# Spare matmuls on TensorE beside the row-maximum products, in an attention and Fourier block

### What is the reference?

```python
# x: (2, 2048, 256) float32
xn = layernorm(x)
q = rope((xn @ wq).reshape(2, 2048, 16, 16))
k = rope((xn @ wk).reshape(2, 2048, 4, 16));  v = (xn @ wv).reshape(2, 2048, 4, 16)
k, v = repeat over 4 groups, to 16 heads
scores = einsum('bshd,bthd->bhst', q, k) / 4          # causal mask to -inf
o = einsum('bhst,bthd->bshd', softmax(scores), v).reshape(2, 2048, 256) @ wo
y = real(ifft(fft(xn) @ (w_freq_real + 1j * w_freq_imag))) + bias
return x + o + y
```

### Which lines change?

The warm-up has 62 products instead of 44. In the first step two spare products, 128 columns wide, follow the second half of each row-maximum use, into psO. In each step that begins a chunk, and in all steps of the fifth chunk (the first of the second batch), two spare products follow each row-maximum use that lies between the step's own last use and its first scores; they go to the bank of the ring that the next job will fill. In the last step one spare product follows each of the 60 calls of scores, into the first bank of psA.

```diff
-    WARM = 44
+    WARM = 62
+    SPARE = 2
...
+    ring_job = {}
+    for k, job in reversed(list(enumerate(PE_ORDER))):
+        ring_job[k] = ring_job.get(k + 1) if job[0] in ("a", "pv", "e") else ((("s",) + job[1:]) if job[0] == "b" else job)
+    SPARE_AT = {}
+    for n in range(KV, STEPS):
+        if n % KV == 0 or n // KV % NJ == 0:
+            first = PE_ORDER.index(("b", BEGIN[n], 0))
+            for k in range(PE_ORDER.index(("a", LAST_USE[n], 1)), first):
+                if PE_ORDER[k][0] == "a" and PE_ORDER[k][2] == 1:
+                    SPARE_AT[k] = ring_job[k]
...
+            def half_of(job):
+                return HALF * (job[2] % 2) if job[0] == "s" else 0
+
+            def spare(bank, v, lo, count):
+                _, n, m, (heads, i, q) = SEQ_A[v]
+                for _ in range(count):
+                    mm(bank, q_st[lo:lo + ROWS, n % (2 * KV), 0, 0:P], k_st[lo:lo + ROWS, slot_of(n // KV - n // KV % NJ + q), n % KV, :], start=True, stop=True)
...
                 if o == 0:
                     last.then_inc(S["a_full"], 1)
+                    if n == 0:
+                        spare(psO[:, :], v, 0, SPARE)
...
                 last.then_inc(S["bank_full"], 1)
+                if n == STEPS - 1:
+                    spare(psA[:, 0, :], LAST_USE[n], 0, 1)
...
-            for job in PE_ORDER:
+            for at, job in enumerate(PE_ORDER):
...
                 elif job[0] == "a":
                     a_use(job[1], job[2])
+                    if at in SPARE_AT:
+                        spare(bank_of(SPARE_AT[at]), job[1], half_of(SPARE_AT[at]), SPARE)
```

### Where does the old version spend its time?

One profiled execution on the slowest core, in us unless ns is written; L12 is line 12 of the kernel. 1 busy time (PEld: TensorE's weight loads), 2 busy tenths in 40 slices (PEclk: granted clock), 3 DMA queues, 4 the chain that ended last, 5 costly groups with the idle time before them and its releaser, 6 DMA issues.

```text
span 1092.9 us, 17590 instructions
## 1 busy us (share of the span) xinstructions
PE 1014.0 (93%) x6792; PEld 503.0 (46%) x6792; DVE 741.8 (68%) x893; ACT 654.0 (60%) x1305; POOL 320.0 (29%) x346
## 2 busy tenths in 40 slices
PE   8588999999999989999999999998999989999886
PEld 6354545445444434533444545544544434444324
DVE  6766576676768887678860466768678887788300
ACT  3215436762767746667776456663577746677771
POOL 6565551174182000182001166153110000100001
PEclk9677559998999989999999799997999979999997
DMA  7636151103400024100005116204300000000000
GB/s 236 118 76 79 40 72 27 30 12 92 75 30 21 2 33 55 40 24 28 1 4 71 27 40 104 43 11 87 50 11 2 2 1 1 22 1 2 1 1 19
DMA packets 35539, 43.46 MB, mean 40 GB/s; under 512 B 9216, under 2 KB 21120, under 8 KB 35456
## 3 DMA queue, kind: packets, MB, share of 16 engines
q1 hardware_dynamic: 35456, 42.35, 20.1%
HBM read 27.13 MB, written 14.68 MB: 38 GB/s over the span
## 4 chain that ended last, share of the span: by engine, by line
PE 76%; ACT 8%; DVE 6%; issue 5%; DMA 2%; SPq 2%; POOL 0%; POOLq 0%; ACTq 0%; DVEq 0%
PE psO L1250 26%; PE psS L1236 17%; PE psA L1189 17%; ACT prob_sb L905 6%; PE psS L1166 4%; DVE pmax L1028 3%; PE psS L1221 3%; PE psS L1223 2%; PE psA L1194 2%; PE psS L1173 1%; DMA q_st<-parts_scratch 1%; PE psA L1204 1%; PE psO L1265 1%; DVE pmax L1026 1%; ACT oraw_sb L914 1%
## 5 line engine op out<-in xcount | busy, mean ns | idle before, releaser
L905 ACT ACTIVATE prob_sb<-psS 128x512 f32<-128x512 f32 (+2 forms) x1152 | 578.6, 581 | 259.4 <-PE psS L1236 256.3
L1028 DVE TENSOR_REDUCE pmax<-psA 128x2 f32<-128x1024 f32 x384 | 458.6, 1220 | 130.2 <-PE psA L1189 128.8
L1236 PE MATMUL psS<-q_st,k_st 50*128 50x512 f32 (+3 forms) x1280 | 419.8, 440 | 16.2 <-ACT prob_sb L905 13.8
L1189 PE MATMUL psA<-k_st,q_st 48*128 48x512 f32 (+3 forms) x1280 | 368.5, 444 | 22.2 <-DVE pmax L1028 12.5
L1250 PE MATMUL psO<-prob_sb,v_sb 128*32 128x512 f32 (+3 forms) x2560 | 317.4, 571 | 13.9 <-ACT prob_sb L905 10.3
L1189 PEld LDWEIGHTS psA<-k_st,q_st 48*128 48x128 f32 x1280 | 180.8, 201 | 244.2 <-DVE pmax L1028 101.7
L1236 PEld LDWEIGHTS psS<-q_st,k_st 50*128 50x128 f32 x1280 | 206.0, 196 | 139.9 <-ACT prob_sb L905 124.9
L1026 DVE TENSOR_REDUCE pmax<-psA 128x4 f32<-128x512 f32 (+2 forms) x192 | 198.6, 1043 | 88.5 <-PE psA L1194 86.7
L787 POOL TENSOR_SCALAR_AFFINE_SELECT prob_sb<-prob_sb 128x512 f32<-128x512 f32 x128 | 81.4, 637 | 589.1 <-ACT prob_sb L905 588.6
L1250 PEld LDWEIGHTS psO<-prob_sb,v_sb 128*32 128x32 f32 x2560 | 52.7, 111 | 102.3 <-issue 43.9
L1194 PE MATMUL psA<-mask_r,mask_l 64*128 64x64 bf16 (+1 forms) x768 | 81.6, 217 | 0.0
(11 more groups left out here) (86 smaller groups left out, 517.0 us busy)
## 6 DMA issues: line engine op xcount, KB each, us to landing
q_st<-parts_scratch SPq DMA_DIRECT2D x48, 256.0 KB, 10.9
parts_scratch<-parts SPq DMA_DIRECT2D x64, 128.0 KB
k_st<-parts_scratch SPq DMA_DIRECT2D x48, 128.0 KB, 4.3
q_st<-spartT SPq DMA_DIRECT2D x256, 2.0 KB
out<-x_sb SPq DMA_DIRECT2D x16, 256.0 KB, 2.2
x_sb<-in_L_attn_x SPq DMA_DIRECT2D x7, 512.0 KB, 4.1
oraw_sb<-in_L_attn_x SPq DMA_DIRECT2D x1, 2048.0 KB, 12.1
parts_scratch<-parts SPq DMA_DIRECT2D x32, 64.0 KB
```

Source lines behind the costliest of these rows:

```text
L905: nc.scalar.activation(prob[:, g % DEEP, r0:r0 + hp, s0:CH], psS[:, bank % RING, 0:hp * w].rearrange("p (h s) -> p h s", h=hp), ACT.Exp).t ...
L1028: nc.vector.reduce_max(pmax[:, heads[0]:heads[0] + 3:2, i, q], psA[:, two:two + 2, :], AX.X).then_inc(S["a_free"], 1)
L1189: last = mm(bank[:, k * w:(k + 1) * w], q_st[lo:lo + ROWS, n % (2 * KV), heads[o * per + k] % 2, i * P:(i + 1) * P], k_st[lo:lo + ROWS, sl ...
L1236: last = mm(bank[:, h * w:(h + 1) * w], k_st[lo:lo + FULL, key_slot(n, tile), kv, tile % CT * P:(tile % CT + 1) * P], q_st[lo:lo + FULL, n ...
```

### How fast was the old version?

| | |
|---|---|
| time, median of 2 runs | 1102.1 us (1096.96 to 1107.24) |
| profiled execution, its own time | 1094.82 us |
| its span | 1092.9 us |
| mean granted TensorE clock | 0.918 |
| TensorE matmul busy | 1014.0 us, 93% |
| VectorE busy | 741.8 us, 68% |
| ScalarE busy | 654.0 us, 60% |
| GpSimd busy | 320.0 us, 29% |

### Did it help?

The kernel now needs 2.0% more time.

The changed kernel takes 1129.24 us (median of 11 runs, 1120.93 to 1139.17) against 1107.05 us before (10 runs, 1096.96 to 1111.73): ratio 1.0204, 95% interval 1.0161 to 1.0246. It is about 22 us slower; whether that is more or less than 2%, the interval leaves open. Ratios here leave out executions more than 1.5% above a kernel's fastest, so that a ratio can lie nearer to 1 than two medians do.

The account below looks back on a forecast made before the run. TensorE was taken to bound the kernel, busy 93% of the span, with its clock at times halved. 1102 - 14 (clock dips) + 4 (warm-up) + 2 (last step) = 1094 us, range 1079 to 1109.

Parts of the forecast that it names:

- the spares at the chunk starts: Chunk starts: two spares after each maximum product fill part of TensorE's waits for VectorE; 14 us off.
- the size of a spare: Chunk starts: some 1,500 columns of spares in about 10 us; last step: up to 0.1 us per spare.
- six uses: Chunk start: six maximum products, each followed by two spares, were assumed to fall into about 10 us.
- The gain of 14 us from the clock: Later chunk starts and the end: about 29 us lost to slow clock, about half of the dips to go, 14 us off.
- Half of the dips: Falls of the granted clock at later chunk starts and the end, each some 7 us of clock short; about half go.
- The warm-up: Opening: 18 more products of two instructions each, 0.105 us per instruction, add 3.8 us on the path.
- The last step: Last step: 60 spares at up to 0.1 us, 2 us of the 6 lasting; the tail's gain is counted in the dips.
- The strongest way to the other side: Whole kernel: spares too thin to hold the clock anywhere, only their time and the longer warm-up remain; 1108 us.

Follow-up runs that it names:

- the kernel with the longer opening alone: The kernel before with a warm-up of 62 and the 12 spare products of the first step, nothing else; 1110.18 us, ratio 1.0109.

### Why was the prediction wrong?

The forecast was 1094 us, most likely no change beyond 2%, with a range up to 1109. The kernel took 1129 us, 22 us slower than the 1107 us before.

**The main cause.** 158 spare products, put behind the row-maximum products at the starts of chunks and around the fifth chunk, take TensorE's time on the path. It is not a loss of clock: the traces have 180.9 us at half clock against 179.1, while TensorE is busy 49.2 us longer. With the 158 alone the kernel took 1136.02 us against 1097.65, ratio 1.0353. Ahead of the fifth chunk, in a stretch that both kernels run wholly at full clock, 38 of them make TensorE busy 8.16 us longer, and the stretch 8.0 us longer (80.8 to 88.8 us). That is 0.215 us each, with nothing hidden. With the 58 spares around the fifth chunk left out, the other 100 alone took 1119.44 us, 16.6 us less than all 158; with all 158 cut to a quarter of their columns the ratio was 1.0193, and with only the waits for a free bank of PSUM that they need, 1.0063. Part of these single ratios is the clock, which fell for longer in the last step of each of these kernels; the stretch at full clock is the clean measure.

**The step that failed: the spares at the chunk starts were put at no cost.** They were to fill waits for VectorE, and the sum has a gain of 14 us for them and no term for their time. Where TensorE had work behind them they cost all of it (8.0 us for 38). At the other chunk starts about half: the 100 there take some 30 us of TensorE by an estimate, and with them alone the last step began 15.0 us later than before.

**With it failed the size of a spare.** It was read as 128 columns and, in the last step, 0.1 us or less. In `mm(out, stationary, moving)` the 128 columns belong to the stationary operand; the moving one is a whole row of 512 keys. The trace has 48x512 for every one of the 230, 0.215 us at full clock and about double at half clock.

**The step that was missing: where they stand.** The prediction reckoned six uses (row-maximum products with spares behind them) at a chunk's start, in TensorE's waits; the trace has seven to nine there, and 19 ahead of the fifth chunk. The rule puts spares between a step's last row-maximum product and its first scores. Ahead of the longest chunks that is a wait in part. Ahead of the fifth chunk, whose steps are short, it is a stretch of some 30 us in which TensorE works through the scores of the chunk before; TensorE was busy 95% of it. The prediction did not name this place, and its loss was the largest: 7.8 us in the two steps ahead of the chunk, and 10.5 us in the chunk's four steps.

**The gain of 14 us from the clock did not come.** Half of the dips were to go. The time at half clock is 179.1 us before and 180.9 us after. One dip of 6.8 us, at the third chunk's start, went; those at the fourth and the eighth went from 10.2 to 20.5 us and from 13.7 to 20.5 us, that in the fifth from 13.7 to 17.1 us, and one of 6.8 us came up at 705 us, while two smaller changes went the other way (17.1 to 13.7 us, 3.4 to 0). Ahead of the last step the half clock grew by 13.7 us; in it, where other spares stand, 11.8 us went. Spares of 512 columns did not hold the clock at the chunk starts.

**The warm-up.** 3.8 us were forecast; the transposes behind it start 3.9 us later (17.42 against 13.57 us), and step 0 3.5 us later. This term was right for its own place. What the prediction left out is the effect further on: with the longer warm-up and the first step's 12 spares alone the kernel took 12.5 us more than before, since its last step also ran slower (74.2 against 64.2 us in the traces).

**The last step had the wrong sign.** 2 us were to be lost by its 60 spares, and their gain was counted only for the tail. With them alone the kernel is faster: 1095.26 against 1100.92 us, ratio 0.9927. In this step VectorE has no more maxima, ScalarE's exponentials and TensorE's products wait for each other in short turns, and the clock may fall in the middle of it. In one trace each, five other kernels without these spares spent 41 to 56 us of 73 to 78 us there at half clock, and the kernel before 15.2 of 64.2. With the spares it was 1.5 of 60.8 us, and 3.4 of 62.5 in the whole change. So this part gave back some of what the 158 cost: the whole change (1.0204) is faster than the 158 alone (1.0353).

**The strongest way to the other side** was told with the right sign and half of the mechanism, spares that only cost time, at 1108 us. Its size failed with the width of a spare and the missing fifth chunk.

**What stays open.** What the parts cost alone does not add up to the whole (38.4, 12.5 and -5.7 us against 22), since each of them also moves where the clock falls later. The traces show where it fell, one execution for each kernel. Of the other executions only the mean clock is known: 0.896 to 0.914 in 26 of the kernel before, against 0.918 in its trace, so that its last step may often have run slower than the 64.2 us shown. How the loss divides between the spares' own time, the waits for a bank and the clock is shown only in the stretch at full clock (8.0 us with the products, 1.4 us with the waits alone).

### What carries over to other kernels?

A spare matmul is free only where TensorE then waits for another engine anyway, and a place chosen for its waits can still hide only half of it, as here: price it from its moving operand (0.215 us for 512 columns here), and look at the busy share of the very stretch that the placement rule selects, not of the wait that the rule has in mind. The same product was worth -0.7% where TensorE and ScalarE took short turns (60 of them) and +3.5% between row maxima (158 of them), so try such places one by one. Filling waits paid here only in the last step, and whether a dip was filled is read from the granted clock, not from the busy share.

### What did the runs show of the hardware?

The clock fell without any long wait. In the kernel with the longer opening alone, at the beginning of the last step:

```profile
1030.00:1034.00 4.00, 3.84 (x28) 1.42 (x25) 0.00 (x0) 3.05 (x6) 0.24 (x1) 1.00 0.02 3
1034.00:1038.00 4.00, 3.10 (x16) 0.90 (x14) 0.00 (x0) 3.12 (x7) 0.00 (x0) 1.00 0.00 0
1038.00:1042.00 4.00, 3.18 (x12) 0.73 (x11) 0.00 (x0) 2.14 (x6) 0.00 (x0) 0.58 0.00 0
1042.00:1046.00 4.00, 3.99 (x13) 1.34 (x13) 0.00 (x0) 2.42 (x5) 0.64 (x1) 0.50 0.00 0
```

TensorE was busy 3.84 and 3.10 us of 4 before its clock fell from 2.4 to 1.2 GHz, with no single wait much over 0.5 us, and it stayed there for 23.9 us while TensorE was busy nearly all the time. The kernel before does the same work 6.6 us earlier, with the same busy times, and kept its clock:

```profile
1023.40:1027.40 4.00, 3.84 (x28) 1.39 (x25) 0.00 (x0) 3.05 (x6) 0.27 (x1) 1.00 0.02 3
1027.40:1031.40 4.00, 3.09 (x16) 0.93 (x14) 0.00 (x0) 3.09 (x7) 0.00 (x0) 1.00 0.02 4
1031.40:1035.40 4.00, 2.97 (x15) 0.99 (x14) 0.00 (x0) 3.30 (x8) 0.62 (x1) 1.00 0.00 0
```

They match from 955 us on (948.4 us in the kernel before): in the first 67 us from there TensorE is busy 65.41 and 65.40 us with 464 matmuls, at full clock in both. So what TensorE did in this stretch does not by itself tell whether the clock falls; the last step stands at an edge, and a few us of shift earlier in the kernel can go with 10 us and more at its end. The Trainium skill, TensorE: Matmul & The Clock Gate, tells of such a fall in its section "A second HAM failure mode: psum-queue depth-cycling": short idle times between groups of matmuls, frequent enough, make the clock swing between its two levels. The fall at 1038 us, after waits of some 0.5 us at most, agrees; the kernel before, with the same waits, did not show it. The section "What's actually happening" adds that the chip's look at the activity does not start with the kernel; that would fit a clock that falls in one kernel and not in the other over the same work, but no run here isolates it.

At half clock ScalarE, which waits for TensorE's scores in this step, is slowed with it: it was busy 13.15 of 24 us in that dip,

```profile
1038.00:1062.00 24.00, 22.39 (x77) 6.27 (x80) 0.00 (x0) 13.15 (x28) 1.27 (x2) 0.51 0.00 1
```

and 19.15 of 24 us near the same place in the kernel before, at full clock:

```profile
1031.50:1055.50 24.00, 20.85 (x120) 6.68 (x119) 0.00 (x0) 19.15 (x39) 1.91 (x3) 1.00 0.00 1
```
